# A 16-tile decoder layer: keys' projection and mask issued on TensorE ahead of the newest tile's first scores

**Profile.** How to read it: one execution, slowest core, us unless ns; L and a number is a source line. 1 busy time by engine, 2 the same in 40 slices (tenths; PEclk the granted TensorE clock), 3 DMA queues, 4 the chain that set the end, 5 groups by cost and what they waited for, 6 DMA issues and landing times. The chain is left out here.

```text
span 211.9 us, 6849 instructions
## 1 busy us (share of the span) xinstructions
PE 187.0 (88%) x2173; PEld 137.5 (65%) x2173; DVE 172.1 (81%) x597; ACT 121.1 (57%) x341; POOL 100.6 (47%) x169
## 2 busy tenths in 40 slices
PE   3957899999999999999999998767888999999920
PEld 0444575685685685685685665646457999999910
DVE  3246988888888888888999999897877999999950
ACT  2143474655655655655646645525469888988710
POOL 1034243743743743743734648777205445554560
PEclk9999999999999999999999999997899999999995
DMA  5723364454634756653212010011021243200000
GB/s 190 255 73 101 104 190 144 122 176 132 181 108 144 204 153 181 183 110 92 86 28 76 26 37 5 28 63 42 28 60 56 64 105 85 74 28 35 28 10 0
DMA packets 22594, 20.18 MB, mean 95 GB/s; under 512 B 4103, under 2 KB 17420, under 8 KB 22560
## 3 DMA queue, kind: packets, MB, share of 16 engines
q1 hardware_dynamic: 21024, 17.24, 29.2%
q0 software_dynamic: 1248, 2.12, 2.9%
q10 hardware_dynamic: 288, 0.39, 0.5%
HBM read 16.10 MB, written 4.10 MB: 95 GB/s over the span
## 5 line engine op out<-in xcount | busy, mean ns | idle before, releaser
L1509 POOL DMA_INDIRECT out<-res,xs x23 | 22.3, 971 | 21.9 <-DVE res L1403 21.6
L1424 POOL TENSOR_SCALAR ve<-mv 128x1 f32<-128x1 f32 x30 | 5.8, 192 | 52.5 <-DVE mv L1005 33.2
L979 DVE TENSOR_REDUCE sc_max<-ps_sc 128x16 f32<-128x1024 f32 x16 | 19.6, 1222 | 9.8 <-PE ps_sc L437 9.6
L734 PE MATMUL ps_sc<-w_sb,ht_sb 128*128 x184 | 24.5, 276 | 0.2 <-issue 0.2
L817 ACT ACTIVATE kbd<-qkt,cst 128x128 f32<-128x128 f32 x64 | 20.4, 390 | 6.2 <-POOL qkt L1491 5.9
L788 ACT ACTIVATE pbt<-ps_bt 128x512 f32<-128x512 f32 x32 | 17.4, 594 | 11.1 <-PE ps_bt L474 11.0
L1502 POOL DMA_INDIRECT pages<-x,place_i x16 | 16.1, 1005 | 15.2 <-issue 13.4
L437 PE MATMUL ps_sc<-kbd,qkt 32*64 32x256 f32 x256 | 21.1, 400 | 1.9 <-ACT kbd L817 1.4
L734 PEld LDWEIGHTS ps_sc<-w_sb,ht_sb 128*128 128x128 f32 x184 | 22.4, 192 | 0.4 <-issue 0.4
L795 ACT ACTIVATE p_sb<-s_sb,s_nmax 128x512 f32<-128x512 f32 x16 | 11.5, 721 | 17.2 <-DVE s_nmax L962 17.1
L517 PE MATMUL ps_s<-kt_sb,xt 128*128 128x512 f32 x32 | 18.9, 675 | 1.8 <-DMA xt<-in_x_t 1.8
(11 more groups left out here) (220 smaller groups left out, 458.9 us busy)
## 6 DMA issues: line engine op xcount, KB each, us to landing
x_and_scale<-in_x_and_scale SPq DMA_DIRECT2D x15, 320.0 KB, 3.7
near_sb<-in_w SPq DMA_DIRECT2D x8, 256.0 KB, 2.5
w_sb<-in_w SPq DMA_DIRECT2D x8, 256.0 KB, 4.0
pages<-blank SPq DMA_DIRECT2D x23, 65.0 KB, 3.4
xs<-pages SPq DMA_DIRECT2D x23, 65.0 KB, 1.8
xt<-in_x_t SPq DMA_DIRECT2D x16, 64.0 KB, 3.3
ct<-in_ctx_t SPq DMA_DIRECT2D x16, 64.0 KB, 1.9
mk<-in_mask SPq DMA_DIRECT2D x16, 64.0 KB, 2.0
```

Of the source, the lines that this page charges most:

```text
L734: mm = nc.tensor.matmul(ps_y[y.place % 2], ht_sb[y.place % 2][:, f * P:(f + 1) * P], w2_sb[:, bass.ds(expert * (FB * D) + f * D, D)], star ...
L979: nc.vector.tensor_reduce(sc_max[:, :], ps_sc[:, :].rearrange("p (h k) -> p h k", k=S), AX.X, ALU.max).then_inc(scmax_ready, 1)
L1509: pool.indirect_dma_start(out, bass.IndirectOffsetOnAxis(xs[done.index][:, D:D + 1].bitcast(U32), 0), res[done.place][:, :], None, bounds_ ...
```

**Starting point.**

| | before |
|---|---|
| median of 3 runs | 214.89 us (214.31 to 215.23) |
| profiled execution | 213.72 us, span 211.9 us |
| TensorE matmul busy (PE) | 187.0 us, 88% |
| VectorE busy (DVE) | 172.1 us, 81% |
| ScalarE busy (ACT) | 121.1 us, 57% |
| GpSimd busy (POOL) | 100.6 us, 47% |
| mean granted TensorE clock | 0.982 |

**Reference program.**

```python
# first attention: q = x, 512 keys, a scale for each key taken from x
qk = einsum('bsd,btd->bst', q, k)
out = einsum('bst,btv->bsv', softmax(qk * scale[:, None, :]), v)
x = layernorm(x + out)
# second attention, 16 heads of 8 features over the context
qh, kh = rope(heads(x @ Wq)), rope(heads(ctx @ Wk)); vh = heads(ctx @ Wv)
score = einsum('nhqd,nhkd->nhqk', qh, kh) / sqrt(8)
attn = softmax(where(mask == 0, -10000.0, score))
x = layernorm(x + einsum('nhqk,nkhd->nqhd', attn, vh) @ Wo + bo)
# experts, each token to its best one
x = layernorm(x + gate * (relu(x @ W1[e] + b1[e]) @ W2[e] + b2[e]))
```

**Change tried.** Slots 0 and 1 keep their order. In every full slot from that of tile 2 on, TensorE now issues the keys' projection of p first, then the mask of q, and only then the first scores of tile a. The semaphores and their waits go with the functions. The slot of tile 15 has its own order and is not changed, nor are the other engines.

```diff
             def full_slot(a, p, q, r, w, c):
-                if a.index != 1:
-                    keys_scores(a)
+                if a.index <= 1:
+                    if a.index == 0:
+                        keys_scores(a)
+                    keep_warm(1, ps_bt[:, 0:BANK])
                 if a.index == 0:
-                    keep_warm(1, ps_bt[:, 0:BANK])
                     keys_scores(Tile(0, 1))
-                if a.index == 1:
-                    keep_warm(1, ps_bt[:, 0:BANK])
+                if p:
+                    project_keys(p)
                 if q:
                     set_mask(q)
-                if p:
-                    project_keys(p)
+                if a.index > 1:
+                    keys_scores(a)
                 if q:
                     near_scores(q)
```

**After the run.** Run time went up by 1.3%.

The changed kernel is slower: 217.84 us median (216.89 to 222.34, 6 runs) beside 214.81 us for the kernel before (214.31 to 215.94, 6 runs), a ratio of 1.0127 with a 95% interval of 1.0089 to 1.0165, so about +2.7 us. Two of its six runs were disturbed (about 222.3 us) and are left out of the ratio; the other four have a median of 217.42 us. The profiled execution took 217.63 us, with a span of 215.8 us.

What follows compares the result with a forecast made beforehand. TensorE was taken to bound the kernel where the change acts; 0.4 us at tile 3 plus 1.0 us at tiles 13 and 14 made +1.4 us, some perhaps lost in the drain, so 216.1 us, range 214.5 to 217.2 us.

Steps and rivals of the forecast that it cites:

- a sum of +1.4 us: Whole kernel: 0.4 us from the slot of tile 3 plus about 1.0 us from those of tiles 13 and 14.
- The direction: Whole kernel: slower, chance 0.51; within half a per cent 0.36, faster 0.13.
- Eleven or so steady slots cost nothing: Steady slots: head scores start when they did, and VectorE's 0.97 us idle ahead of the row maximum takes the delay; 0 us.
- That a steady slot keeps its length: Steady slots: only the first scores' scaling is late, by 0.65 us; head scores start as before, so TensorE's slot is unchanged.
- the strongest way to the other side: New neighbours hide a weight load better, say 0.1 us less in each of 13 slots; faster had chance 0.13.
- The upward risk that the prediction named: Steady slots: x1, ready at about 74.3, might come late for its transpose at 74.47; margin only 0.15 us.
- The term for tile 3: Slot of tile 3: the projection fills only about 0.4 us of the mask's wait for VectorE; head scores slip some 0.4 us.
- The term for tiles 13 and 14: These slots: VectorE has no idle time, so scaling 0.5 to 0.6 us late goes through almost whole, about 1.0 us together.
- some of it may be lost in the drain's waits: Drain: part of the +1.4 us may not reach the time; no separate size given, forecast 216.1 us.

**Why the prediction was wrong.**

The prediction was 216.1 us, by a sum of +1.4 us, with a range of 214.5 to 217.2 us; measured were 217.84 us and a ratio of 1.0127 (1.0089 to 1.0165), about +2.7 us. The direction was right; the sum was about half of what was measured. It charged three slots (a slot is named here after its newest tile): that of tile 3 with 0.4 us, and those of tiles 13 and 14 with 1.0 us together. All other slots it put at nothing.

**The main cause of the loss, which the prediction left out: the keys' projection waits for a late load at tiles 10 and 11.** The projection reads the context of its tile and waits on a semaphore that counts the tile's mask as well; SyncE issues both loads one slot earlier. In the slots of tiles 8 to 10 SyncE also issues the stores that blank the expert stage's pages, eight in a slot and seven in the last, and the next loads stand behind them on the queue. Moved to the head of the slot, the projection found its load not landed: TensorE stood idle for 0.53 and 0.81 us, and these two slots became 0.60 and 0.89 us longer. With the old order in these two slots alone the ratio fell from 1.0127 to 1.0055; with the stores spread over six slots, which alone changed nothing (0.9999), it fell to 1.0052. Either way a little over half of the loss, 1.5 to 1.6 us, is gone, and in the traces both edits give back about 1.46 us. With the new order at these two tiles alone the kernel took 0.41% more (0.10 to 0.72%), about 0.9 us, and its profile lost 0.42 us there. The wait isn't a fixed amount: in that profile the queue took 6.36 us from the first of eight stores to the mask and the mask 2.7 us to land, in the changed kernel's 6.73 and 3.2 us. A part of the wait is the mask's alone. In the changed kernel TensorE's idle time began at 79.34 and 87.88, and the context landed at about 79.3 and 88.2; so I estimate that a projection that waited for the context only would have waited nothing at tile 10 and, as the slot of tile 11 would then have begun 0.5 us earlier, about 0.8 us there, instead of 1.34 us in all. No run tested that.

**The step that failed was "Eleven or so steady slots cost nothing".** There were ten of them, and two of these, those of tiles 10 and 11, cost 1.49 us. The step was worked out from one slot, that of tile 9, and checked against the engines only: head scores, scaling, x1 (the normalised output of the first attention). It didn't ask what else each moved instruction waits for. The trace before had the answer. The masks that the projection waits for landed about 0.8 and 1.1 us behind the heads of the slots of tiles 10 and 11, and at tile 11 the projection's weight load, 1.39 us behind the head, named the mask's transfer as its releaser. That row was no delay, as the gap ahead of it, 0.23 us, was the same in the slot before; but it says that the load landed within 0.23 us of its use. Such an instruction has next to no margin; moved to the head of the slot, it waits for its load. The Trainium skill, in "DMA: Bandwidth & Descriptors", section "Rules for kernel authors", has the rule that this change breaks: issue the DMA early, do compute, and "wait on its semaphore late". The traces agree: with the wait at the head of the slot, 0.53 and 0.81 us of the transfers were exposed that nothing exposed before. The same page, in its section "Anatomy of one DMA — SWDGE (gpsimd) path", puts the fixed part of a transfer at about 2.0 us (fitted there for transfers issued from GpSimd); here the mask's 64 KB, issued from SyncE, took 2.0 us in the median from issue to landing, but up to 4.1 us.

**That a steady slot keeps its length was right.** With the new order only at tiles 2, 4 to 9 and 12 these slots kept the length that they had before (7.94 us from tile 5 on), but for one, and the time was 0.26% more, not told from zero (-0.07 to 0.60%). So the strongest way to the other side, a weight load hidden better, did not happen either, nor its opposite.

**The upward risk that the prediction named, x1's margin of 0.15 us, cost 0.27 us in one slot.** In the slot of tile 8 VectorE pauses for 0.24 us ahead of x1 in both kernels, with no releaser shown. Before, x1 was still ready 0.49 us ahead of its transpose; with the scaling later, x1 came late, and TensorE waited 0.20 us. The steady slots kept a margin of 0.11 us. The same wait stands in every trace that has the new order at tile 8.

**The term for tile 3, 0.4 us, was right.** In the changed kernel the mask's matmuls waited 0.36 us for VectorE's reading of the scores, and 0.44 us remained at tile 4.

**The term for tiles 13 and 14, 1.0 us, was right in mechanism, too small in the trace (1.3 us) and probably too large in the time.** The prediction had a late scaling of the first scores go through to TensorE, as VectorE is full in these slots. With the new order there alone, VectorE idled 0.45 and 0.54 us ahead of the scaling, TensorE waited 0.49 and 1.02 us for the sum ahead of the transposes (0.33 us once before), and the last tile's first scores came 1.31 us later. Yet the kernel took only 0.22% more (-0.06 to 0.49%), about 0.5 us and at most 1.05 us. The same shortfall, 0.8 to 0.9 us, stands in the two kernels that had the new order here without the late load at tiles 10 and 11: 2.0 us later up to the last tile in the trace, 1.1 to 1.2 us in the time. What gave time back is open. A hint is the granted TensorE clock: over a whole run its median was 0.970 in 31 runs of the kernel before and 0.978 in 10 runs with the new order at tiles 13 and 14. In the 18 us of the drain that begin 22 us behind the last tile's first scores it was 0.91 (a mean over stretches at 1.2 and at 2.4 GHz) in the profiles of these three experiments, and from the last tile's first scores to the end these took 91.9 to 92.0 us. The old order with spread stores and the new order at tiles 2, 4 to 9 and 12 were granted 0.81 there and took 92.6 to 92.7 us. But the profile of the kernel before had 0.91 and 92.1 us as well, that of the changed kernel, which also has the new order there, had 0.81 and 93.1 us, and no run set the clock apart. So this is an explanation that fits, not one that is shown; the prediction had no term for it beyond "some of it may be lost in the drain's waits".

Together: 0.44 (tile 3) + 0.27 (tile 8) + 1.49 (tiles 10 and 11) + 1.30 (tiles 13 and 14) is 3.5 us in the traces up to the last tile. In the time about 2.7 us arrived, by an interval of 1.9 to 3.5 us.

**What to carry to other kernels.**

Before an instruction is moved ahead in an engine's order, list every semaphore it waits on, those of transfers too, and read the slack of each in every slot, not in a typical one: look for the few slots where the queue that feeds it has something else to issue. Compare the time at which each load lands (its issue plus its time to landing) with the place where the instruction would stand, not with where it stands now. A transfer named as the releaser of an instruction is a warning even where it delays nothing: the data landed just then, and the work in front is what hides the load. So place an instruction whose input comes by DMA behind the ones whose input is already there, and see whether its semaphore also counts transfers that it doesn't need.

**What the runs showed of the hardware.**

- Issuing is a cost of the queue by itself: eight stores of 65 KB kept SyncE's queue busy for 3.85 to 5.26 us, where four took about 1.9 us. Where the eight took less than 3.9 us, a load behind them took 1.3 to 2.0 us to issue instead of about 0.4, so that from the first store to the issue of the mask it was 6.0 to 7.0 us in every trace with eight stores. The time of the stores alone doesn't tell how late a load behind them is.
- The loads behind eight stores also took longer to land: the first mask behind them landed 3.3 to 3.7 us after its issue in all six traces with eight stores, and 2.1 and 2.3 us in the two with four. For the second mask the two ranges overlap (2.6 to 3.4 us, and 2.2 and 3.1 us). Whether the stores slow them, or the 320 KB load that eight stores push close ahead of them, no run set apart.
- VectorE's scaling of 128x512 took 0.69 us and began 1.16 us behind the start of its matmul when it had been waiting for it, and 0.63 us when it followed another instruction directly. The late start thus cost VectorE 0.06 us more in each slot than the shift alone.
- Profiles of kernels whose work behind the last tile's first scores is the same differed there by up to 1.2 us (91.88 to 93.08 us), the longer ones with a lower granted clock in the drain (0.81 against 0.91). A difference of half a per cent can't be read from the spans of two single profiles; counted between two instructions ahead of the drain, kernels that should agree do so within 0.03 us: 104.70 and 104.73 us for the old order without and with spread stores, and 106.71 and 106.72 us for the two ways to undo the late load.
